# Decoder layer with routed experts: four expert tiles moved ahead of the expert table

## The edit

Tokens per expert are counted once already after 11 pairs. Whatever the later pairs do, four tiles are full by then (11 x 128 tokens in 8 experts: `FROM * P - E * (P - 1) > (EARLY - 1) * P`). Those four are loaded, transposed, multiplied and put out between the last cross attention and the final table; the final table then covers the other 19 tiles, its numbers shifted by the rows that were taken. In detail:

- VectorE builds an early table in slot 12 and copies four experts' weights after the gate of pair 13; GpSimd computes the shift (8 small operations).
- GpSimd scatters pairs 11 and 12 after it has moved the values of pair 15, and that move is done in two halves, each waited for apart.
- TensorE has 6 filler matmuls in the place of 24.
- For the last three tiles the inverse root is a ScalarE square root and a VectorE reciprocal in the place of GpSimd's power.
- SyncE reads the first two row numbers of the table ahead of its wait for the scatters, and starts the experts' weights in earlier slots.

```diff
+    EARLY, FROM = 4, NT - 5
+    assert FROM * P - E * (P - 1) > (EARLY - 1) * P
+    REST = TILES - EARLY
...
+    ROOTS = 3
...
@ sync
-                z_apart(p + 2)
+                if p + 2 < NT - 1:
+                    z_apart(p + 2)
...
-                for n in range(p, 2 * E, NT - 2):
+                for n in ([2 * p, 2 * p + 1] if p < 4 else [p + 4] if p < 12 else []):
...
+            sp.wait_ge(rows_e_ok, 1)
+            sp.wait_ge(s_ready, 2 * (NT - 2))
+            for n in range(3):
+                sp.wait_ge(scat_ok[n], 16 * len(range(n, FROM, 3)))
+            for n in range(EARLY - 1):
+                early_load(n)
+            wait(sp, o2_ps, NT - 3)
...
+            early_load(EARLY - 1)
...
             sp.wait_ge(rows_ok, 1)
+            first_rows = [row_at(0), row_at(1)]
             sp.wait_ge(pad_ok, 16 * CHUNKS // 3)
             for n in range(3):
                 sp.wait_ge(scat_ok[n], 16 * len(range(n, NT, 3)))
...
@ gpsimd
-                if p >= 1:
+                if 1 <= p < NT - 4:
                     scatter(p - 1)
+            z_stay_end(0)
             rstd(NT - 3)
             scaled_mean(NT - 3)
-            pl.wait_ge(minus_mean_ok, 1)
-            z_stay(NT - 1, NT - 5)
+            z_stay_end(1)
+            early_taken()
+            scatter(NT - 5)
+            scatter(NT - 4)
+            token_number(NT - 3)
             rstd(NT - 2)
             scaled_mean(NT - 2)
-            scatter(NT - 4)
-            token_number(NT - 3)
             scatter(NT - 3)
+            token_number(NT - 2)
+            token_number(NT - 1)
             rstd(NT - 1)
             scaled_mean(NT - 1)
-            token_number(NT - 2)
             scatter(NT - 2)
-            token_number(NT - 1)
             scatter(NT - 1)
...
+            early_power(0)
+            for n in range(1, EARLY):
+                early_power(n)
+                early_out(n - 1)
+            early_out(EARLY - 1)
             tiles(slot)
...
@ tensor
             attend(NT - 1, range(1, 2))
+            early_transposes()
             ranks(NT - 2)
             x2_transpose(NT - 1)
+            pe.wait_ge(experts_in_ok, 32 * E)
+            early_hidden(range(2))
             router_logits(NT - 1)
+            early_hidden(range(2, 9))
             ranks(NT - 1)
             expert_counts()
-            fill(bank[7], 24)
+            early_hidden(range(9, FC * EARLY))
+            fill(bank[7], 6)
...
-            pe.wait_ge(table_ok, 1)
-            pe.wait_ge(experts_in_ok, 32 * E)
+            early_project(0)
+            early_project(1)
             transpose_rows(0, 0)
+            early_project(2)
             transpose_rows(0, 1)
             hidden(0, 0)
+            early_project(3)
+            pe.wait_ge(table_ok, 1)
             tiles(slot)
...
@ scalar
+            for n in range(EARLY - 1):
+                early_gelus(n)
             transposed_copy(0, 0)
+            early_gelus(EARLY - 1)
             transposed_copy(0, 1)
             gelus(0, 0)
             tiles(slot)
+            a(table_in[:, :], eps[:, 0:1], ACT.Sqrt)
+            for t in range(REST - ROOTS, REST):
+                act.wait_ge(ve3_ok, t + 1)
+                a(sd3[:, t % 3, :], ve3[:, t % U % 3, :], ACT.Sqrt).then_inc(sd3_ok, 1)
...
@ vector
+            def early_copies():
+
+                dve.wait_ge(experts_in_ok, 32 * E)
+                for n in range(EARLY):
+                    v.tensor_copy(ew[:, n, :], ew_all[:, bass.ds(early_experts[n], 1), :]).then_inc(ew_e_ok, 1)
...
+                if p == FROM + 1:
+                    early_tiles_of()
                 softmax_end(p + 1)
...
+                if p == FROM + 1:
+                    early_table()
+                if p >= FROM + 1:
+                    early_experts_of(range(EARLY // 2 * (p - FROM - 1), EARLY // 2 * (p - FROM)))
...
             gate(NT - 3)
+            early_copies()
             choose(NT - 2)
...
+            expert_copy(0, 0, expert_load(0, 0))
+            for n in range(EARLY):
+                early_bias(n)
+                early_moments(n)
+                if n + 1 < 4:
+                    expert_copy(0, n + 1, expert_load(0, n + 1))
+                if n >= 1:
+                    early_norm(n - 1)
+            early_norm(EARLY - 1)
             tiles(slot)
```

More of the change, by code:

```diff
@@ L157, in build_program @@
         posi = sb("posi", [P, 3], I32)
+        first_no = sb("first_no", [TILES, E])
+        tile_no_r = sb("tile_no_r", [TILES, E])
+        skip_base_r = sb("skip_base_r", [TILES, E])
+        tile_row_r = sb("tile_row_r", [TILES, 1])
+        f_end = sb("f_end", [TILES, E])
+        cum_k = sb("cum_k", [TILES, E])
+        k_next = sb("k_next", [TILES, E])
+        k_rows = sb("k_rows", [TILES, E])
+        row_e = sb("row_e", [TILES, 1], I32)
+        expert_e = sb("expert_e", [TILES, 1], I32)
         n_int = sb("n_int", [TILES, E], I32)
@@ L186, in part @@
             return flat.rearrange("p (a c n) -> p a c n", c=shape[1], n=shape[2])
+        xs_e = part(EARLY, ROW)
         xs = part(U, ROW)
@@ L197, in build_program @@
         rs3 = part(3, 1)
+        sd3 = part(3, 1)
         ve3 = part(3, 1)
         ot = part(U, D)
+        ht_e = zf[:, 2048:2048 + EARLY * FC * P].rearrange("p (a c n) -> p a c n", c=FC, n=P)
+        r3_e = zf[:, 4608:4608 + EARLY * D].rearrange("p (a n) -> p a n", n=D)
+        yb_e = zf[:, 5120:5120 + 2 * D].rearrange("p (a n) -> p a n", n=D)
+        xst_e = zf[:, 5376:5376 + EARLY * P].rearrange("p (a n) -> p a n", n=P)
+        token_e = part(EARLY, 1)
+        st_e = part(EARLY, 6)
+        mv_e = part(EARLY, 2)
+        ve_e = part(EARLY, 1)
+        rs_e = part(EARLY, 1)
+        ot_e = zf[:, 4096:4096 + EARLY * D].rearrange("p (a n) -> p a n", n=D)
         b01 = pb("b01", [P, 1024])
@@ L279, in build_program @@
         pad_ok = sem("pad_ok")
+        rows_e_ok, table_e_ok, k_ok = sem("rows_e_ok"), sem("table_e_ok"), sem("k_ok")
+        xs_e_ok = [sem(f"xs_e_ok{n}") for n in range(EARLY)]
+        ew_e_ok = sem("ew_e_ok")
+        xst_e_ps, xst_e_ok, h_e_ps, h_e_ok, y_e_ps = (sem("xst_e_ps"), sem("xst_e_ok"), sem("h_e_ps"), sem("h_e_ok"),
+                                                      sem("y_e_ps"))
+        yb_e_ok, r3_e_ok, st_e_ok, mv_e_ok, ve_e_ok, rs_e_ok, o3_e_ok, out_e_ok = (
+            sem("yb_e_ok"), sem("r3_e_ok"), sem("st_e_ok"), sem("mv_e_ok"), sem("ve_e_ok"), sem("rs_e_ok"),
+            sem("o3_e_ok"), sem("out_e_ok"))
         xs_ok = [sem(f"xs_ok{n}") for n in range(U)]
@@ L305, in tiles @@
         def tiles(slot):
-            for t in range(TILES):
+            for t in range(REST):
                 slot(t // U, t % U)
@@ L361, in ahead @@
         def ahead(i, u, n):
-            if isinstance(i, int) and U * i + u + n >= TILES:
+            if isinstance(i, int) and U * i + u + n >= REST:
                 return None
@@ L456, in _, with early_load, row_at @@
                         sp.dma_start(w2_all[:, n - E, :, :], w2[:, n - E, :, :]).then_inc(experts_in_ok, 16)
+            def early_load(n):
+                at = sp.value_load(row_e[n:n + 1, 0:1], min_val=0, max_val=E * REGION - P)
+                sp.dma_start(xs_e[:, n, :], routed[bass.ds(at, P), :]).then_inc(xs_e_ok[n], 16)
+            sp.wait_ge(rows_e_ok, 1)
[5 more added lines that the diff above has]
+            wait(sp, o2_ps, NT - 3)
+            for half in range(2):
+                heads_of = slice(HP // 2 * half, HP // 2 * (half + 1))
+                sp.wait_ge(kz_ok, number[VALUES, NT - 1, 2 * half + 1] + 1)
+                for b in range(2):
+                    h2 = 1 - b
+                    sp.dma_start(z_all[L * h2:L * (h2 + 1), (NT - 1) % 3, b, heads_of, :],
+                                 z_in[(NT - 1) % 2][L * b:L * (b + 1), h2, heads_of, :]).then_inc(z_end_ok[half], 16)
+            early_load(EARLY - 1)
+            def row_at(t):
+                return sp.value_load(row_of[t:t + 1, 0:1], min_val=0, max_val=E * REGION + (SPARE - 1) * P)
             sp.wait_ge(rows_ok, 1)
+            first_rows = [row_at(0), row_at(1)]
             sp.wait_ge(pad_ok, 16 * CHUNKS // 3)
@@ L500, in _ @@
                        allow_small_or_imprecise_dtypes=True).then_inc(seen_ok, 1)
+                g.iota(first_no[:, e:e + 1], [[0, 1]], base=NT * e * (e + 1) // 2, channel_multiplier=0,
+                       allow_small_or_imprecise_dtypes=True).then_inc(seen_ok, 1)
+            g.memset(k_next[:, :], 0.0).then_inc(seen_ok, 1)
             g.iota(tile_row[:, :], [[0, 1]], base=0, channel_multiplier=P,
@@ L570, in z_stay, with early_taken, z_stay_end @@
                     pl.wait_ge(z_stay_ok, 2 * p - 1 + b)
+            def early_taken():
+                pl.wait_ge(table_e_ok, 1)
+                g.tensor_tensor(cum_k[:, :], f_end[:, :], first_no[:, :], ALU.subtract).then_inc(k_ok, 1)
+                pl.wait_ge(k_ok, 1)
```

(169 more changed lines are left out.)

26 lines of the change are left out of this document (15 added, 11 removed).

## The program it belongs to

```python
def _L0_ffn_ref(x, W1, b1, W2, b2, Wr, br):
    logits = x @ Wr + br
    idx = jnp.argmax(logits, axis=-1)
    probs = jax.nn.softmax(logits, axis=-1)
    gates = jnp.take_along_axis(probs, idx[..., None], axis=-1)[..., 0]
    ...
    for ei in range(e):
        h = jax.nn.gelu(xf @ W1[ei] + b1[ei], approximate=False)
        y = h @ W2[ei] + b2[ei]
        mask = (idxf == ei).astype(xf.dtype)
        out = out + y * (gf * mask)[:, None]
    return out.reshape(b, s, d)
x = _layernorm(x + _L0_attn_ref(x, ...), axis=-1)            # keys and values are parameters, gelu scores
x = _layernorm(x + _L0_xattn_ref(x, ctx_768, ...), axis=-1)  # 16 heads, softmax over 64 context rows
x = _layernorm(x + _L0_ffn_ref(x, ...), axis=-1)             # one expert of 8 for each token
```

## The kernel as it stood

| what | value |
|---|---|
| median of 3 runs (lowest to highest) | 280.41 us (280.07 to 281.99) |
| the profiled execution: its own time, its span | 278.55 us, 276.8 us |
| busy share of the span: PE, DVE, ACT, POOL | 93%, 72%, 60%, 48% |
| last cross-attention matmuls of pair 15 | 208.43 to 209.52 us |
| last operation of the table on DVE (L1427) | 215.29 us |
| first matmul of the first tile (L945) | 220.25 us |
| first copy of an expert's weights (L1438) | 216.47 us, 0.50 us long |
| last matmul of the last tile (L961) | ends 266.52 us |
| last scatter to the output (L618) | starts 272.35 us |

### Its profile

One profiled execution on the slowest core, in us unless ns is written; L12 is line 12 of the kernel. 1 busy time (PEld: TensorE's weight loads), 2 busy tenths in 40 slices (PEclk: granted clock), 3 DMA queues, 4 the chain that ended last, 5 costly groups with the idle time before them and its releaser, 6 DMA issues. The chain is left out here.

```text
span 276.8 us, 6833 instructions
## 1 busy us (share of the span) xinstructions
PE 257.1 (93%) x2146; PEld 202.7 (73%) x2148; DVE 200.0 (72%) x635; ACT 166.1 (60%) x400; POOL 134.0 (48%) x202
## 2 busy tenths in 40 slices
PE   8899999999999999999999999998976899999940
PEld 3699999587866866876786786785754399999930
DVE  3356997886589688689678778767976338888860
ACT  3785739675745845854864774684564067667620
POOL 5003653120515525724744554463666106988884
PEclk9999999999999999999999999999999899999985
DMA  3999996442247326416525523531540121222110
GB/s 98 353 391 385 386 385 155 102 114 61 59 120 205 87 74 173 106 55 172 128 51 149 123 60 110 127 89 36 123 116 25 35 51 50 64 55 74 36 36 8
DMA packets 19762, 34.80 MB, mean 126 GB/s; under 512 B 3357, under 2 KB 10239, under 8 KB 19600
## 3 DMA queue, kind: packets, MB, share of 16 engines
q1 hardware_dynamic: 18336, 31.98, 40.2%
q0 software_dynamic: 1248, 2.14, 2.4%
q10 hardware_dynamic: 144, 0.26, 0.3%
HBM read 11.61 MB, written 11.71 MB: 84 GB/s over the span
## 5 line engine op out<-in xcount | busy, mean ns | idle before, releaser
L1040 ACT ACTIVATE kp_all<-b 128x512 f32<-128x512 f32 x64 | 34.1, 650 | 1.4 <-PE b L782 0.7
L533 POOL TENSOR_TENSOR ve<-mv,eps 128x1 f32<-128x1 f32 x16 | 3.0, 187 | 64.5 <-DVE mv L1324 64.5
L1134 ACT ACTIVATE kp_all<-b,kp_all 128x128 f32<-128x128 f32 x92 | 26.3, 371 | 13.1 <-PE b L952 13.1
L842 PE MATMUL b<-z_all,pt_sb 128*64 128x128 f32 x512 | 31.7, 276 | 1.7 <-DMA z_all<-x_in 1.5
L810 PE MATMUL b<-kp_all,x1t_all 128*64 128x512 f32 x128 | 30.3, 594 | 0.0
L842 PEld LDWEIGHTS b<-z_all,pt_sb 128*64 128x64 f32 x512 | 27.7, 137 | 2.5 <-issue 1.9
L618 POOL DMA_INDIRECT out<-kp_all x23 | 25.0, 1088 | 4.9 <-issue 4.9
L756 PE MATMUL b<-ctxt_hi,a_hi 128*128 128x256 f32 x104 | 26.5, 293 | 0.0
L757 PE MATMUL b<-ctxt_again,a_lo 128*128 128x256 f32 x104 | 25.4, 282 | 0.0
L961 PE MATMUL b<-w_all,kp_all 128*128 x184 | 24.5, 276 | 0.6 <-DVE kp_all L1460 0.4
L1073 ACT ACTIVATE x2t<-b 128x128 f32<-128x128 f32 x16 | 4.4, 277 | 33.6 <-PE b L850 33.6
(11 more groups left out here) (161 smaller groups left out, 645.3 us busy)
## 6 DMA issues: line engine op xcount, KB each, us to landing
routed_rows<-pad_row SPq DMA_DIRECT2D x9, 990.0 KB, 16.2
z_all<-x_in SPq DMA_DIRECT2D x16, 256.0 KB
z_all<-z_all SPq DMA_DIRECT2D x14, 256.0 KB
ew_all<-in_experts SPq DMA_DIRECT2D x8, 322.0 KB, 5.0
w_all<-in_w SPq DMA_DIRECT2D x8, 256.0 KB, 4.9
kp_all<-routed_rows SPq DMA_DIRECT2D x23, 66.0 KB, 1.8
x_in<-in_x SPq DMA_DIRECT2D x2, 512.0 KB, 6.2
ctxt_left<-ctxt_lo SPq DMA_DIRECT2D x28, 32.0 KB, 2.3
```

The lines of the kernel that those rows point to most:

```text
L842: m = mm(o[L * b:L * (b + 1), :], pt_sb[:, c, L * b:L * (b + 1)], z_all[:, p % 3, b, c, :], start=(c == 0), stop=(c == HP - 1))
L1040: m = a(kp_all[:, at % 2, 2 * g:2 * g + 2, :], o.rearrange("p (c t) -> p c t", t=256), ACT.Copy)
L1134: a(ht[:, u % 2, c, :], bank[2 + u % 2][:, P * c:P * (c + 1)], ACT.Gelu, bias=ew[:, u, F + c:F + c + 1]).then_inc(h_ok, 1)
```

## Measured

The edit cost 1.0% of the run time.

The changed kernel takes 282.22 us (median of 18 runs, 281.81 to 284.48) against 279.71 us before (18 runs beside it). The ratio is 1.010, with a 95% interval of 1.008 to 1.012: slower by 2.5 us, not faster by 4.3. The profiled execution after took 283.58 us with a span of 281.9 us.

What follows compares the result with a forecast made beforehand. Router, rank, last scatter and tile loads set the gap, then TensorE is the chain at 1.89 us a tile; -5.8 - 1.2 - 0.3 + 3 = -4.3 us gives 276.1 us, range 272.6 to 279.6 us.

Steps and rivals of the forecast that it cites:

- the stretch of the tiles: TensorE's chain to 266.5 us: four tiles at 1.89 us leave, 7.6 us, but two projections stay, 1.8 us; 5.8 us off.
- the end: Output scatters at the kernel's end: GpSimd loses the last powers of 0.58 us to ScalarE, about 1.2 us less.
- row numbers read early: First row numbers of the table, read ahead: may give 0.3 us.
- delay of the last scatter: Chain that opens the tiles: insertions on GpSimd and VectorE delay it by 3 us, part of each falling into idle time.
- the gap was free for work: TensorE between last cross-attention matmuls (209.5 us) and first tile (220.25 us): only filler runs, so early tile work fits.
- counter-case: Insertions add up on one chain, late projections meet a TensorE clock low for longer: 7.5 us lost, about 282 us.
- The way to the other side: Insertions on one chain: early table 2 us, GpSimd 3, weight copies 2, plus low clock; over 1% slower had chance 0.10.

Runs made afterwards that it cites:

- both edits: The changed kernel with pair 11's scatter and the shift's operations moved forward, pair 14's norm ahead of pair 12's scatter, and the early table as constants: 274.60 us, 0.981 of before.

## Review

### Why the prediction was wrong

The prediction was 276.1 us, 4.3 us faster; the kernel became 2.5 us slower (282.22 against 279.71 us). Its sum was 5.8 us off the stretch of the tiles, 1.2 off the end and 0.3 for row numbers read early, against 3 us of delay of the last scatter. The two traces have 2.8, 1.0 and 0.8 us against 9.8.

**The main cause, shown.** The early work was put into the instruction streams of VectorE and GpSimd ahead of router steps that the final table waits for. The first of the table's tiles starts at 229.14 us in place of 220.25, 8.9 us later, and that is more than the four early tiles and the shorter end give back (2.8 and 1.0 us in the same traces). With the early table given as constants and GpSimd's operations put back in an order where pair 14's norm does not wait, and the four early tiles still computed early, that tile starts at 220.72 us and the kernel takes 274.6 us: 7.6 us less than the changed kernel and 5.0 less than the kernel before. The table alone gives 4.5 us (277.72 us), the order alone 4.2 us (277.99 us).

**That the gap was free for work: right.** Before, TensorE ran fillers from 213 to 220 us while rows and loads were awaited. With the two insertions off the chain the gain is 5.0 us; without any delay the prediction's own terms would have made it 7.3.

**The delay of the last scatter, put at 3 us "since part of each falls into idle time": this step failed.** It measured 9.8 us (214.94 to 224.75). The insertions were seen and roughly priced one by one, but the prices were then cut as if they fell into slack. They did not:

- The early table with its register reads held the choice for pair 12 for 2.2 us after its other input was ready (193.61 to 195.80 us), and TensorE, in order, could not start the attention of pair 13. The ranks of pair 12 came 3.8 us later than before, of which 3.2 vanish when the table is given (193.71 for 196.90 us). In these 3.2 lie 0.87 us of a small VectorE addition (1.02 us in place of 0.15) that ended together with a GpSimd copy; the prediction had no such term, and what set it off was not tested.
- GpSimd had idle time, but at other places: it ran nothing from 200 to 205 us. Pair 14's norm had its input at 211.38 us and started at 215.69, behind the shift of the table and two scatters. With these moved, the inverse root came at 212.25 us in place of 215.97. The Trainium skill, page "PSUM — Partial Sum Buffer", section "Engine vs sequencer instructions", says that the queues of ScalarE, VectorE and GpSimd are strictly first in, first out; this trace agrees for GpSimd, where the norm waited 4.3 us with its input ready until the rest of the shift and two scatters were done.
- The prediction gave TensorE's clock a price only in its counter-case. Idle for 3.92 and 3.41 us, TensorE did the next work at half speed: the attention of pair 13 took 3.68 in place of 1.97 us, and 14 matmuls of hidden products 3.33 in place of 1.81. The prediction counted those hidden products as work in the gap, but they stand in TensorE's order ahead of the ranks of pair 15, which started 1.8 us after their input was ready (221.28 and 223.11 us). Fillers in these two idle times alone, with every wait left in, gave 4.0 us (278.26 us). So about half of the late start is the waits, and about half is the half speed that they brought on. The Trainium skill, page "TensorE: Matmul & The Clock Gate", section "HAM oscillation — how this bites in real kernels", describes a kernel whose matmuls start slow after each wait for a DMA. These two rows agree, with waits for VectorE's choice in the place of a DMA.

The way to the other side that the prediction named, early table, GpSimd and weight copies adding up on one chain, is close to what happened. But its price of 7.5 us gives 280.6 us by the prediction's own terms (280.41 - 7.3 + 7.5) and not the 282 that it states, so that its nearness to 282.22 is luck. The weight copies mattered least: only where GpSimd's operations were moved did they hold the choice for pair 14, until 214.44 us. And the clock was low elsewhere than it said: the late projections of the early tiles ran at 0.99 and 1.00 (225 to 235 us), while the attention of pair 13 and the hidden products ran slow.

**The stretch of the tiles, put at 5.8 us less: too much.** From the first transposition to the last projection it went from 45.12 to 42.32 us, 2.8 us less. In the traces of the other kernels with four early tiles it lies between 40.2 and 42.0 us, so 3.1 to 4.9 us less. In the changed kernel's trace TensorE stands idle for 2.45 us ahead of the third projection of the table's tiles, a wait that the prediction did not have. A theory that the early tiles' normalisation, waiting for GpSimd, holds up the first late projections was tried and fell: putting it later took that idle time down to 0.88 us, but gave 0.1 us alone and 0.5 us with the other two edits, within the noise. Why 1 to 3 us of this gain are missing stays open.

**The end, put at 1.2 us less, and the row numbers read early, put at 0.3 us: right in kind.** What follows the start of the last projection shrank from 11.43 to 10.44 us, 1.0 us, and the step from the last scatter to the first tile load from 3.43 to 2.59 us, 0.84 us. Neither part of the change was tried alone.

The two profiled executions differ by 5.1 us where the medians differ by 2.5. The late start itself repeats: in the kernel with only the later normalisation, which has the same head, the first of the table's tiles starts at 229.05 us. Which stretch makes the remaining difference between executions was not found.

### What to carry to other kernels

Work that is moved into a gap of one engine also lands in the in-order streams of the engines that prepare it, and there it counts in full if anything on the critical chain stands behind it. Price such an insertion by the wait of the next critical instruction on that engine, not by the engine's busy share, and put it where that engine waits anyway: here a scatter and the shift's operations on GpSimd, moved forward to the end of the loop, and a norm put ahead of another scatter gave 4.2 us back. Where the chain must wait, look at what TensorE does meanwhile: an idle time of a few microseconds can be paid a second time by slow matmuls behind it, if these stand on the chain.

### What the runs showed of the hardware

- Two reads of a table entry into registers on VectorE took 1.6 us (194.18 to 195.80 us in the changed kernel), more than the nine small table operations ahead of them (192.65 to 194.15 us).
- An addition of 128x8 elements on VectorE took 1.02 us in place of 0.15 and ended at 186.28 us, when a copy on GpSimd ended (186.27 us); the same in three more kernels (0.99 to 1.02 us). That the copy held it is not shown.
- TensorE fell to the lower level of its clock after idle times of 3.92 and 3.41 us, and it kept the full clock when fillers stood in both (17 and 16 matmuls); in the kernel with both edits it kept it through the late router steps, where its idle times ahead of the ranks of pairs 13 to 15 were 0.75, 0.91 and 0.35 us. With the later normalisation added, and 0.43 and 0.91 us of idle time ahead of the ranks of pairs 13 and 14, the trace has granted clocks of 0.82 and 0.84 in 210 to 220 us.
- The length of a single idle time does not tell what follows, as that shows and this: with both edits TensorE's 2.10 us of idle time in the tiles (ahead of 230.87 us) was followed by a granted clock of 0.66 in 230 to 235 us, while 2.45 us in the changed kernel (ahead of 239.84 us) was followed by 1.00 in 240 to 250 us.
